# W0 picked by one-hot products, x and A loaded in fewer rows, x2 transposed into the accumulators

**Trace summary.** One profiled execution on the slowest core, in us unless ns is written; L12 is line 12 of the kernel. 1 busy time (PEld: TensorE's weight loads), 2 busy tenths in 40 slices (PEclk: granted clock), 3 DMA queues, 4 the chain that ended last, 5 costly groups with the idle time before them and its releaser, 6 DMA issues.

```text
span 169.9 us, 2619 instructions; the slowest of 8 cores (162.6 to 169.9 us)
## 1 busy us (share of the span) xinstructions
PE 155.9 (92%) x834; PEld 132.7 (78%) x834; DVE 86.1 (51%) x130; ACT 74.5 (44%) x125; POOL 69.9 (41%) x63
## 2 busy tenths in 40 slices
PE   5784399999999999999999999999999999999971
PEld 4584399988888888888888888888887986887840
DVE  2330361683759494813439433062430664679893
ACT  3010528973541837319953230343522213693650
POOL 2876000775898887503084032333322210034440
PEclk9969879999999999999999999999999999999996
DMA  4899939859639946160224202010000000000303
GB/s 34 244 169 284 295 87 214 255 164 268 196 104 287 355 181 189 60 185 0 66 50 135 67 25 62 4 48 0 0 0 0 6 0 0 0 0 4 123 0 123
DMA packets 7276, 18.19 MB, mean 107 GB/s; under 512 B 1328, under 2 KB 1984, under 8 KB 7008
## 3 DMA queue, kind: packets, MB, share of 16 engines
q1 hardware_dynamic: 5440, 11.41, 23.7%
q0 software_dynamic: 1824, 6.63, 13.7%
HBM read 16.98 MB, written 1.05 MB: 106 GB/s over the span
## 4 chain that ended last, share of the span: by engine, by line
PE 83%; another core or an unknown queue 5%; DMA 3%; issue 2%; DVE 2%; ACT 1%; SPq 1%; DVEq 0%; ACTq 0%
PE turn L875 50%; PE xp L875 22%; PE rank L875 9%; DMA b1raw<-b1t 3%; PE turn L884 2%; DVE gl L645 1%; ACT xth L470 1%; SPq L346 1%; DVE gh L823 0%; DVEq L97 0%; DVE x3s L645 0%; DVE fo L838 0%; ACT x3s L470 0%; SPq L348 0%
## 5 line engine op out<-in xcount | busy, mean ns | idle before, releaser
L875 PE MATMUL turn<-xth,wgh 128*128 128x512 f32 (+1 forms) x88 | 34.6, 393 | 0.0
L875 PE MATMUL turn<-xth,wgl 128*128 128x512 f32 (+1 forms) x88 | 34.5, 392 | 0.0
L875 PE MATMUL turn<-xtl,wgh 128*128 128x512 f32 (+1 forms) x88 | 34.3, 390 | 0.0
L663 DVE TENSOR_TENSOR actf<-turn,sil 128x512 f32<-128x512 f32 (+1 forms) x11 | 7.6, 692 | 41.3 <-PE turn L875 41.3
L875 PE MATMUL xp<-wdh,actr 128*128 128x512 f32 (+3 forms) x98 | 28.4, 374 | 0.0
L405 POOL TENSOR_TENSOR actr<-actf,actr 128x512 fp32r<-128x512 f32 (+1 forms) x11 | 15.6, 1419 | 27.1 <-ACT actr L470 27.0
L405 POOL TENSOR_TENSOR btl<-btraw,bth 128x512 fp32r<-128x512 f32 (+1 forms) x11 | 13.9, 1266 | 23.8 <-ACT bth L470 23.1
L645 DVE TENSOR_TENSOR wgl<-wgraw,wgh 128x1024 fp32r<-128x1024 f32 (+1 forms) x11 | 15.9, 1446 | 8.2 <-ACT wgh L470 6.7
L498 ACT ACTIVATE sil<-turn 128x512 f32<-128x512 f32 (+1 forms) x11 | 6.6, 599 | 30.4 <-PE turn L875 30.4
L875 PEld LDWEIGHTS xp<-wdh,actr 128*128 128x128 f32 (+1 forms) x98 | 17.1, 189 | 3.2 <-issue 0.7
L875 PEld LDWEIGHTS turn<-xtl,wgh 128*128 128x128 f32 (+1 forms) x88 | 16.3, 185 | 3.8
(11 more groups left out here) (139 smaller groups left out, 299.7 us busy)
## 6 DMA issues: line engine op xcount, KB each, us to landing
wgraw<-wgu_t SPq DMA_DIRECT2D x10, 512.0 KB
wdraw<-wd_t SPq DMA_DIRECT2D x10, 256.0 KB
xraw<-x SPq DMA_DIRECT2D x4, 256.0 KB
out<-fo SPq DMA_DIRECT2D x3, 256.0 KB, 2.1
wgraw<-wgu_t SPq DMA_DIRECT2D x1, 384.0 KB
b1raw<-b1t SPq DMA_DIRECT2D x1, 256.0 KB
a1raw<-a1t SPq DMA_DIRECT2D x1, 256.0 KB
out<-fo SPq DMA_DIRECT2D x2, 128.0 KB, 1.8
```

The lines of the kernel that those rows point to most:

```text
L663: nc.vector.tensor_tensor(actf[0:m, c % 2, :], bank(("up", c))[0:m, :], sil[0:m, c % 2, :], ALU.mult).then_inc(s_mul, 1)
L875: return nc.tensor.matmul(dst, stat, mov, start=start, stop=stop, skip_group_check=True)
```

**Starting point.**

- median of 3 runs: 172.29 us (171.84 to 172.3)
- the profiled execution, its own time: 171.46 us
- span of the slowest core (core 1): 169.9 us
- spans, cores 0 to 3 (median): 168.8 us, granted clock 0.973
- spans, cores 4 to 7 (median): 163.0 us, granted clock 0.991
- busy on core 1: PE, PEld, DVE, ACT, POOL: 155.9, 132.7, 86.1, 74.5, 69.9 us
- DMA packets of core 1: 7276, of these under 512 B 1328, under 2 KB 1984

**Task.**

```python
x = x + einsum('bct,bcd->bdt', x, W0[ids0])                      # 32 x 32 per sample, 16 kinds
Bx = einsum('bni,bri->bnr', x, B1[ids1])                         # rank 16, 8 kinds
x = x + einsum('bnr,bor->bno', Bx, A1[ids1])
def lora_add(base, inp, A, B):                                   # rank 16, 16 kinds
    t = einsum('bri,bni->bnr', A[ids2], inp)
    return base + einsum('bor,bnr->bno', B[ids2], t) * 0.5
gate = lora_add(einsum('bnh,fh->bnf', x, W_gate), x, A_gate, B_gate)   # F = 1376
up   = lora_add(einsum('bnh,fh->bnf', x, W_up), x, A_up, B_up)
act  = silu(gate) * up
x = x + lora_add(einsum('bnf,hf->bnh', act, W_down), act, A_down, B_down)
h = gelu(einsum('bct,bch->bht', x * cmask, W3[ids3]) + b3[ids3])       # 64 hidden
x = x + (einsum('bht,hs->bst', h, W2) + b2) * tmask
# x is (128, 32, 512), float32
```

**Change tried.** W0 arrives whole, all 16 kinds in one plain transfer; a one-hot of the kind is multiplied with it (two groups on VectorE, two on GpSimd), VectorE sums over the kinds and adds the unit matrix block by block into a zeroed `w0i`. x comes as two transfers of two groups, with 4 KB in a row; all early loads are issued without waits between them. A_gate and A_up lie in one row, so two gathers take the place of four, issued once x has landed. All four groups of x2 are turned straight into the banks of `xp`, so the copies `x2r` and the sums with them go; `x3f` becomes a plain copy of the finished sums, made after the low part. The low part of the adapter's B_down is kept in both halves of the partitions, and its matmul takes 128 rows.

```diff
@@ -74,14 +75,14 @@
     def given(name, shape, dt=F32):
         return nc.dram_tensor(name, shape, dt, kind="ExternalInput").ap()
 
-    x = given("x", [NT, T])
-    ids = given("ids", [P, NI], I32)
-    consts = given("consts", [P, NK])
+    x = given("x", [P, G * T])
+    ids = given("ids", [P, NI + NK], I32)
+    eye = given("eye", [P, P])
     mask8_t = given("mask8_t", [P, QT])
-    w0t = given("w0t", [NA0 * CH * GB, P])
+    w0t = given("w0t", [P, CH * NA0])
     b1t = given("b1t", [P, KH * P])
     a1t = given("a1t", [P, T])
-    agu_t = given("agu_t", [2 * NA2 * RK, T])
+    agu_t = given("agu_t", [NA2 * RK, 2 * T])
     ad_t = given("ad_t", [NA2 * RK * GB, FC * AW])
     bt0_t = given("bt0_t", [NA2 * RK, B0])
     bt1_t = given("bt1_t", [NA2 * RK, B1])
...
@@ -165,17 +165,18 @@
         b1raw, b1h, b1l = sb("b1raw", [P, KH * P], F32), sb("b1h", [P, KH * P], R32), sb("b1l", [P, KH * P], R32)
         a1raw, a1h, a1l = sb("a1raw", [P, T], F32), sb("a1h", [P, T], R32), sb("a1l", [P, T], R32)
         place = at(at_l1)
-        x2r, w3raw = place("x2r", [P, G - 1, T], F32), place("w3raw", [P, 2 * G, P], F32)
+        w3raw, bdl = place("w3raw", [P, 2 * G, P], F32), place("bdl", [P, G, T], R32)
 
         at_w0 = nc.sbuf_base
-        bdh, bdl = sb("bdh", [P, G, T], R32), sb("bdl", [P, Q, T], R32)
+        bdh = sb("bdh", [P, G, T], R32)
         place = at(at_w0)
-        w0raw, w0i = place("w0raw", [P, G, P], F32), place("w0i", [P, G, P], F32)
+        w0raw, w0i = place("w0raw", [P, CH, NA0], F32), place("w0i", [P, G, P], F32)
+        chosen0, w0sel = place("chosen0", [P, G, NA0], F32), place("w0sel", [P, G, CH], F32)
 
         at_bt1 = nc.sbuf_base
         btraw1 = sb("btraw1", [P, Q, B1], F32)
 
-        agt = at(at_bt1)("agt", [P, G, KH * P], F32)
+        agt = at(at_bt1)("agt", [P, Q, 2 * KH, 2, SIDE], F32)
 
         at_act = nc.sbuf_base
         actr = sb("actr", [P, ARING, 2, NT], R32)
...
         at_wd = nc.sbuf_base
         wdh, wdl = sb("wdh", [P, DRING, T], R32), sb("wdl", [P, DRING, T], R32)
 
-        aguraw = at(at_wd)("aguraw", [P, G, T], F32)
...
-        TURNS = ([("agu", 0), ("t1", 1), ("agu", 1), ("agu", 2), ("agu", 3)] + [("x2r", g) for g in range(G - 1)]
+        TURNS = ([("agu", 0), ("t1", 1), ("agu", 1), ("agu", 2), ("agu", 3)]
...
@@ -336,23 +337,25 @@
         def b_arrived(eng, c):
             eng.wait_ge(*((d_bt0, 16 * Q) if c < EARLY else (d_bt1, 16 * Q)))
 
+        def pick_w0(engine, g):
+            return engine.tensor_tensor(w0pick[:, g], w0raw[:], chosen0[:, g, :].unsqueeze(1).broadcast_to([P, CH, NA0]), ALU.mult)
+
         block = ctx.enter_context(nc.Block())
 
         @block.sync
         def _(sp):
             sp.dma_start(idt[:], ids).then_inc(d_ids, 16)
 
-            def load_x(g):
-                sp.dma_start(xraw[:, g, :], x[g * P:(g + 1) * P, :]).then_inc(d_x[g], 16)
-
-            sp.dma_start(kc[:], consts).then_inc(d_consts, 16)
+            def load_x(q):
+                sp.dma_start(xraw[:, 2 * q:2 * q + 2, :].rearrange("p g t -> p (g t)"),
+                             x[:, 2 * q * T:(2 * q + 2) * T]).then_inc(d_x[q], 16)
+
+            sp.dma_start(w0raw[:].rearrange("p d k -> p (d k)"), w0t).then_inc(d_w0, 16)
             load_x(0)
+            sp.dma_start(b1raw[:], b1t).then_inc(d_b1, 16)
             load_x(1)
-            sp.dma_start(b1raw[:], b1t).then_inc(d_b1, 16)
-            sp.wait_ge(d_x[0], 16)
-            load_x(2)
-            sp.wait_ge(d_w0[0], 16)
-            load_x(3)
+            sp.dma_start(ident[:], eye).then_inc(d_consts, 16)
+            sp.dma_start(a1raw[:], a1t).then_inc(d_a1, 16)
 
             def load_wgu(c):
                 if c >= WRAW:
@@ -364,9 +367,7 @@
                     sp.wait_ge(s_wdl, c - DRAW + 1)
                 sp.dma_start(wdraw[0:width(c), c % DRAW, :], wd_t[c * P:c * P + width(c), :]).then_inc(d_wd[c % DRAW], 16)
 
-            sp.wait_ge(d_w0[1], 16)
-            sp.dma_start(a1raw[:], a1t).then_inc(d_a1, 16)
-            sp.wait_ge(d_agu[1], 16)
+            sp.wait_ge(d_agu[0], 16)
             load_wgu(0)
             sp.dma_start(mask8[:], mask8_t).then_inc(d_mask, 16)
             sp.wait_ge(d_bt0, 16 * Q)
@@ -394,12 +395,14 @@
 
             nc.gpsimd.iota(steps[:], pattern=[[1, T]], base=0, channel_multiplier=0,
                            allow_small_or_imprecise_dtypes=True).then_inc(s_steps, 1)
+            pool.wait_ge(d_w0, 16)
+            pool.wait_ge(s_chosen0, 1)
+            for g in POOL_PICK:
+                pick_w0(nc.gpsimd, g).then_inc(s_pick_pool, 1)
             pool.wait_ge(s_idx, 1)
-            for g in range(G):
-                gather(w0raw[:, g, :], w0t, idx0, g, d_w0[g])
-            pool.wait_ge(s_idx, 5)
-            for g in range(G):
-                gather(aguraw[:, g, :], agu_t, idxa, g, d_agu[g])
+            pool.wait_ge(d_x[1], 16)
+            for q in range(Q):
+                gather(aguraw[:, q, :], agu_t, idx2, q, d_agu[q])
 
             def low(dst, src, high, s):
                 nc.gpsimd.tensor_tensor(dst, src, f(high), ALU.subtract).then_inc(s, 1)
@@ -416,6 +419,7 @@
 
             for q in range(Q):
                 gather(btraw0[:, q, :], bt0_t, idx2, q, d_bt0)
+            pool.wait_ge(s_idx, 3)
 
             def ad_gathers(a, z):
...
@@ -521,13 +525,9 @@
                 act.wait_ge(s_l1b, q + 1)
                 copy(half(x2full, q), xp_half(q), s_x2f)
 
-            def x2_rows(g):
-                act.wait_ge(s_x2t, g + 1)
-                copy(x2r[:, g, :], bank(("x2r", g))[:], s_x2r)
-
-            def agu_copy(g):
-                act.wait_ge(s_agut, g + 1)
-                copy(agt[:, g, :], bank(("agu", g))[:], s_agt)
+            def agu_copy(i):
+                act.wait_ge(s_agut, i + 1)
+                copy(agt[:, i // 2, :, i % 2, :], bank(("agu", i))[:].rearrange("p (k n) -> p k n", n=SIDE), s_agt)
 
             def ad_high(u):
                 if u == 0:
@@ -542,10 +542,10 @@
             nc.scalar.activation(lead[:], tm[:, 0:1], ACT.Copy)
             act.wait_ge(d_b1, 16)
             copy(b1h[:], b1raw[:], s_l1wh)
-            act.wait_ge(d_consts, 16)
-            copy(identr[:], ident, s_identr)
             x1_high(0)
             x1_high(1)
...
@@ -560,8 +560,6 @@
             x2_high(1)
             b_high(0)
             w_high(0)
-            for g in range(G - 1):
-                x2_rows(g)
             tg_high(0)
             tg_high(1)
             for c in range(FC):
@@ -597,8 +595,8 @@
                 copy(tokens(td[side(odd)], odd), tokens(tm[side(odd)], odd), s_tdh)
 
             def x3_high(n):
-                g, t, src = PARTS[n][0], steps_of(n), x3_of(n)
-                x3_ready(act, n)
+                g, t, src = PARTS[n][0], steps_of(n), x3_sums(n)
+                act.wait_ge(s_x3, n + 1)
                 if n >= 2:
                     act.wait_ge(s_hid, 2 * before(n) + 2)
...
@@ -662,10 +660,18 @@
                 m = width(c)
                 nc.vector.tensor_tensor(actf[0:m, c % 2, :], bank(("up", c))[0:m, :], sil[0:m, c % 2, :], ALU.mult).then_inc(s_mul, 1)
 
+            def w0_sum(g):
+
+                dve.wait_ge(s_pick_pool if g in POOL_PICK else s_pick_dve, g // 2 + 1)
+                nc.vector.tensor_reduce(w0sel[:, g, :], w0pick[:, g], axis=mybir.AxisListType.X, op=ALU.add).then_inc(s_summed, 1)
+
             def w0_plus(g):
 
-                dve.wait_ge(d_w0[g], 16)
-                nc.vector.tensor_tensor(w0i[:, g, :], w0raw[:, g, :], ident, ALU.add).then_inc(s_w0i, 1)
+                dve.wait_ge(s_summed, g + 1)
+                for j in range(GB):
+                    own = slice(j * CH, (j + 1) * CH)
+                    last = nc.vector.tensor_tensor(w0i[own, g, own], w0sel[own, g, :], kc[own, K_UNIT:NK], ALU.add)
+                last.then_inc(s_w0i, 1)
 
             def x1_low(q):
...
@@ -714,24 +719,36 @@
                 return kc[:, k:k + 1]
 
             nc.vector.memset(tm[:], 0.0).then_inc(s_warm, 1)
+            nc.vector.memset(w0i[:], 0.0)
             dve.wait_ge(d_ids, 16)
-            for dst, o, n, k, per in ((idx0, I_C0, G, I_P0, CH * GB), (idx2, I_C2, Q, I_P2, RK), (idx3, I_C3, 2 * G, I_P3, CH * 2),
-                                       (idxd, I_CD, AS, I_PD, RK * GB)):
+            nc.vector.tensor_tensor(chosen0[:], idt[:, I_C0:I_C0 + G].unsqueeze(2).broadcast_to([P, G, NA0]),
+                                    idt[:, I_KIND:I_KIND + NA0].unsqueeze(1).broadcast_to([P, G, NA0]), ALU.is_equal).then_inc(s_chosen0, 1)
+
+            def indices(dst, o, n, k, per):
                 nc.vector.scalar_tensor_tensor(out=dst[:], in0=idt[:, o:o + n], scalar=float(per),
                                                in1=idt[:, k:k + 1].broadcast_to([P, n]), op0=ALU.mult, op1=ALU.add).then_inc(s_idx, 1)
-            nc.vector.scalar_tensor_tensor(out=idxa[:], in0=idt[:, I_CA:I_CA + G], scalar=float(RK),
```

(151 more changed lines are left out.)

**Effect.** Change in run time: -3.3%.

The kernel after takes 166.12 us (median of 4 runs, 166.09 to 167.3), the kernel before in the same session 172.30 us (171.84 to 172.59): ratio 0.967, 95% interval 0.960 to 0.975, that is 6.2 us less. In every run of the kernel before whose cores are on record, those of one die (0 to 3 on some chips, 4 to 7 on others) were longer than those of the other; that is part of what the change moved, so it is not set aside.

What follows compares the result with a forecast made beforehand. The slowest core's start was taken as bound by ScalarE's wait on an unknown releaser, not by arithmetic. From 172.3 us, 5.0 (start) and 1.5 (end) come off: 165.8 us, range 162.6 to 171.4.

Steps and rivals of the forecast that it cites:

- The start: Layer 0 to the x1 copies on the slowest core: the second copy ends at 15.6 instead of 20.6 us, winning 5.0 us.
- the end: Adapter matmuls and x3 copies: near 1 us from five full adapter matmuls plus 0.5 us from the sum, 1.5 in all.
- ScalarE's late copies: Layer 0 sums copied only at 18.65 us, after 9.18 us on an unknown releaser; the change was taken to end this wait.
- halved x packets and the held A gathers leave a pause in the traffic: Early loads: with the W0 gathers gone too, a pause lets through whatever holds ScalarE back; part of the 5.0 us.
- an undisturbed core gains nothing from the new W0 path: Start on the shorter die: b1l near 14 us, second x1 low part near 16.9 us as on core 4 before; no gain.
- VectorE's chain: New W0 path at the start: passes, small sums and index work take about 9 us from W0's landing near 5 us to b1l.
- The low part of x1: After the layer 0 copies: the second x1 low part ends near 16.9 us, as on core 4 before (15.69 plus 1.23).
- five full ones: 64-row adapter matmuls at the end, 0.43 us with an issue gap before them: at half, five full ones save near 1 us.
- the sum ahead of the x3 copies: End, ahead of the first x3 copies: the 0.69 us sum goes, its replacement copy comes later; counted as 0.5 us.

**Why the prediction was right in its time, and wrong in three of its steps.**

It gave 165.8 us, and 166.1 us was measured. The start gave 3.5 us of the slowest core's span where 5.0 was counted, the end 2.0 where 1.5 was; the times differ by 6.2 us, a little more than these 5.5, since the execution profiled before, at 171.46 us, was below its median of 172.3. That the sum came within 0.3 us is thus partly luck: a start counted too high, an end counted too low, and 0.7 us that no step of the prediction had.

**The main cause, as forecast: ScalarE's late copies are gone.** ScalarE copies layer 0's sums in two halves. Before, the four cores of one die went on with them only at 18.38 to 18.65 us, two cores with both halves and two with the second, released by nothing that the profile names; on core 1 the last matmul was over at 14.66, 4.0 us earlier. After, the second copies start within 0.1 us of the last matmul on seven cores and within 0.5 us on core 3, on the slowest core at 16.73 us, and the dies' medians, 5.8 us apart before, are 0.1 us apart. That brings the first silu of the slowest core from 38.67 to 35.15 us. The other part of the gain is the end: from the first silu on the slowest core needs 2.0 us less (131.2 to 129.3 us), the others 1.6 to 2.3. Together this is the 5.5 us of span that the slowest core lost.

**The step "halved x packets and the held A gathers leave a pause in the traffic": false in what makes the pause.** Without the hold the kernel after takes 165.8 us, with x loaded as before 165.5 us, with its plain loads in 1 KB pieces 165.7 us; and x in half as many packets, alone in the kernel before, gives 171.8 against 172.0 us. What counts are the gathers themselves, by how many GpSimd issues without a break. W0's four taken out of the kernel before, alone, give 2.6 us (168.9 against 171.5 us), A's four made two, alone, 2.8 us (169.3 against 172.0 us). With two gathers fewer, GpSimd's unbroken run of gathers ends at 13.51 us instead of 15.96 on core 1, and the copies come at 15.80 us instead of 18.65: the release follows the end of the run. W0's alone does not move the last release (18.09 to 18.60 us); it puts the first copy on time and lets the matmuls end 0.8 to 1.8 us before that release instead of up to 5.4. The two parts overlap: W0's alone brings the dies to 0.7 us of each other, and with the end's 2.0 us off its 168.9 us it stands at 166.9, most of the way to 166.1. Neither part is needed by itself: with W0 gathered again the kernel after takes 167.4 us, with A in four gathers 169.4 us (a median of runs from 166.7 to 183.4), and neither profiled execution has a late copy. Of the three things that the prediction took for the pause, W0's gathers hold; A's smaller number is the second cause, their hold and x's rows are none.

**The step "an undisturbed core gains nothing from the new W0 path": it loses 1.7 to 3.4 us.** On cores 4 to 7, on time in both kernels, the first silu moves from 31.4–32.0 to 33.7–35.2 us. The prediction summed VectorE's chain, about 9 us from W0's landing to b1l, and that was near: from the first product to b1l are 9.9 us on each core (7.00 to 16.88 on core 4, 4.87 to 14.78 on core 1). What failed is its beginning and its second consumer. W0 lands not near 5 us everywhere but so that the products start between 4.87 and 7.00 us; and layer 0 waits for the same chain: on core 4 its matmuls run from 10.62 to 16.65 us instead of from 9.03 to 14.46. The low part of x1, forecast to end near 16.9 us, ends at 19.77. So the start gave 3.5 us, where 5.0 was counted. One row shows where VectorE's chain stretches (after, core 4: ns min/median/max, first to last start in us; the second row is the same engine's sum over kinds):

```profile
L673 DVE TENSOR_TENSOR w0i<-w0sel,idt x16: 169/184/1209, 8.6 to 15.1; 32x32 f32<-32x32 f32 x16
L666 DVE TENSOR_REDUCE w0sel<-w0pick x4: 675/685/685, 7.8 to 13.1; 128x32 f32<-128x512 f32 x4
```

One small add takes 1209 ns where the median is 184; it begins at 8.87 us, just after GpSimd's second product (8.78 to 10.03 us), and ends at 10.08. The sums, which read one operand, keep 675 to 685 ns, also the one that runs beside GpSimd's first product (7.80 to 8.48 us). The Trainium skill, "SBUF — State Buffer", section "Who interferes with whom", states that a VectorE instruction with two SBUF inputs contends with a GpSimd instruction that reads SBUF, that the order of issue decides which of them blocks, and that on trn2 a reduction never contends; this trace agrees, 1209 against 184 ns and 675 to 685 ns.

**The end was mis-sized: 1.5 us forecast, 2.0 measured.** The end's parts alone, put into the kernel before, bring the rest from 131.2 to 129.3 us. From an adapter pair's first matmul to the next matmul the time shrinks by 0.28 us at the first pair (0.74 to 0.46) and by 0.30, 0.30, 0.29 and 0.18 at the other four: 1.35 us, where 1.0 was counted for five full ones (the last two have half the columns). The remaining 0.6 us is near the 0.5 us that the prediction had for the sum ahead of the x3 copies; it was not run apart from the adapter.

**Not settled.** Why one die's cores get the release late is not shown, and no run names what holds it. The traces narrow it: what is late is TensorE's signal. On core 1 before, the recorded updates of the semaphore that layer 0's matmuls raise stand at 18.56, 18.66 and 18.75 us, though these matmuls are shown to end at 10.99 to 14.66; on core 4 all four stand within 0.02 us of the shown ends. ScalarE's own signal was prompt: on core 2 VectorE and TensorE take up its first copy within 0.15 us of the end at 15.04 us. Nor does ScalarE wait for instructions: core 1's first instruction load after its start is at 31.55 us. The Trainium skill, "Perfetto Trace Analysis", section "Tensor Engine Instruction (MATMUL, LD_WEIGHTS)", says that the end of a matmul in a profile is computed from its size, and that the signal goes out later, once PSUM has acknowledged; no run here shows which of these steps is the late one.

That a long unbroken run of gathers does it fits all eleven traces. On the die concerned (the one that is longer in the kernel before on the same chip), every copy whose matmuls ended with at most four gathers of a run issued started within 0.5 us of them. With five or more issued it waited 0.3 to 7.4 us, unless ScalarE was still at the copy before. On the other die none waited more than 0.1 us. The kernel after with A in four gathers, which has a run of six, fits too: on the die concerned at most four of the six had been issued when the matmuls ended. But the kernel before with nothing changed except a break in its run of ten was not tried. One rival stands untested: in every trace the cores of the die concerned also have fewer recorded semaphore updates (before, 1375 to 1415 a core against 1705 to 1712), so the recording itself may take part, or suffer from the same cause.

**What to carry to other kernels.**

Before pricing a change by the slowest core, lay the same stage of an undisturbed core beside it: the difference says what can be won at most, and the undisturbed core says what the new path itself costs. A wait whose releaser the profile can't name may still be removable by what runs beside it: look for what ends shortly before the release on every core, then change each suspect alone, since here the plausible one (long rows, fewer packets) did nothing and the gathers did. Split a gain at one milestone that every run has, such as the first silu: start and end then add up, and a single-part run tells which of them it owns.

**What the runs showed of the hardware that was not expected.**

- The late copies stay with one die, and which one it is changed with the chip: cores 0 to 3 in the run shown before the change, cores 4 to 7 on the chip of the run with the end's parts alone (162.0 and 166.1 us). Each counted from its own first instruction, its four cores are released within 0.27 us before (18.38 to 18.65), 1.95 to 2.69 us after their GpSimd had issued the last of ten gathers.
- The wait costs more than its length. After 5.15 us without a matmul, TensorE's granted clock on core 1 before is 0.50 (1.2 GHz) in the stretch that follows, and 1.00 (2.4 GHz) on core 4 after, where it was idle 1.13 us. The slowest core's gain of 2.4 us at the end of the low part of x1 (22.13 to 19.77 us) grows to 3.5 us at the first silu; an estimate from the window below, 2.7 us of matmuls that would take half as long at twice the clock, gives 1.35 us of it, near the 1.2 us by which it grows. The windows, before then after (stretch, its length in us, busy us of PE, PEld, DVE, ACT, POOL, then PE's clock, DMA share, GB/s):

```profile
19.80:22.50 2.70, 2.69 (x12) 2.70 (x13) 2.33 (x2) 1.30 (x2) 0.00 (x0) 0.50 0.89 267
```

```profile
17.70:20.00 2.30, 2.24 (x18) 2.25 (x19) 2.30 (x3) 0.78 (x3) 0.61 (x1) 1.00 0.98 232
```

- Loading the same bytes in 1 KB pieces, 8124 packets instead of 6972, cost nothing that was measured: 165.7 us.
- With A in four gathers, held until x has landed, the last of the four landed 8.17 us after its issue, and that landing, not the copies, then set the first silu (37.07 us on that core).
- The product over 128 x 512 elements takes GpSimd 1257 ns, and 1772 ns where VectorE's own product ran beside its start (after, core 4); VectorE's takes 0.69 us.
